# Second attention layer: query tile with four key tiles first, feed-forward products among its scores

## The edit

The slots are swapped, so that slot 0 has four key tiles (16 natural units, pairs 0 to 7) and slot 1 two (8 units, pairs 8 to 11). The two feed-forward products are issued after natural units 5 and 11 of slot 0; ScalarE copies their result out of the bank into a new tile, and VectorE adds it to the selected rows after pair 5 instead of ahead of pair 1. ScalarE, not VectorE, copies the second slot's stacked queries. Between pairs 0 to 3 two natural units of slot 1 are issued, where four were. The second slot's values are weighed into another bank (bank 2, the first of the natural scores), so it doesn't wait for the copy of the first. "shift 1" stands after pair 4, "sum 0" after pair 10, "context 0" after pair 11, "final 0" behind the last weighing.

```diff
--- before.py
+++ after.py
@@ -22,8 +22,8 @@
 B, S, D = 4, 512, 128
 TT = S // P
 SLOTS1 = 2
-QTILES = ((0, 3), (1, 2))
-SEL_FROM = ((0, 1), (3, 2))
+QTILES = ((3, 0), (2, 1))
+SEL_FROM = ((3, 2), (0, 1))
 H, HD = 16, 8
 G, GH = 4, 4
 GW = GH * HD
@@ -60,7 +60,7 @@
 RING = 6
 
 
-KEYS1 = (2, 4)
+KEYS1 = (4, 2)
 NATS = [(n, g, kv, 4 // KEYS1[n]) for n in range(SLOTS1) for g in range(G) for kv in range(0, GH, 4 // KEYS1[n])]
 NATS_OF = [[u for u, x in enumerate(NATS) if x[0] == n] for n in range(SLOTS1)]
 PAIRS = [(n, [((2 * k + a) % GH, k // 2) for a in range(2)]) for n in range(SLOTS1) for k in range(2 * KEYS1[n])]
@@ -70,7 +70,8 @@
 
 
 SMALL = ["qkv", "shift 0", "shift 1", "sum 0", "context 0", "final 0", "sum 1", "context 1", "final 1"]
-SMALL_AT = {3: ["shift 1"], 6: ["sum 0"], 7: ["context 0"], 8: ["final 0"]}
+SMALL_AT = {4: ["shift 1"], 10: ["sum 0"], 11: ["context 0"]}
+FFN_AFTER = {5: 0, 11: 1}
 
 
 def spans(*widths):
@@ -209,6 +210,7 @@
         xl1 = sb("xl1", [P, SLOTS1 * P], F32R)
         hid1 = hid_f[:, :, 0:SLOTS1 * P]
         rope_k, rot_k = (gate_b[:, 4 + n, 0:TT * GW].rearrange("p (t c) -> p t c", t=TT) for n in range(2))
+        ffn_s = sb("ffn_s", [P, SLOTS1 * P])
         vals1 = sb("vals1", [P, TT, GH * VW])
         rope_q, rot_q = (gate_b[:, 7, n * SLOTS1 * P:(n + 1) * SLOTS1 * P].rearrange("p (t c) -> p t c", t=SLOTS1)
                          for n in range(2))
@@ -260,6 +262,7 @@
         H_BANK, Y_BANK, S_BANK, PV_BANK, SHIFT_BANK, MISC = 0, 2, 3, 5, 6, 7
 
         PV1_BANK, SMALL_BANK, NAT_BANK, T_BANK = 0, 1, 2, 4
+        PV1_OF = (PV1_BANK, NAT_BANK)
         FFN_BANK = T_BANK + 3
 
         def bank(i):
@@ -511,6 +514,10 @@
                 act.wait_ge(f_full, f + 1)
                 nc.scalar.activation(hid1[:, f, :], bank(T_BANK + f)[:, 0:SLOTS1 * P], ACT.Relu, bias=b1_1[:, f:f + 1]
                                      ).then_inc(f_done, 1)
+            act.wait_ge(stack1_full, 4)
+            copy(q1_st[0:SPLIT, 1, :], ps[0:SPLIT, PV1_BANK, :]).then_inc(stack1_act, 1)
+            act.wait_ge(ffn_full, 1)
+            copy(ffn_s[:, :], bank(FFN_BANK)[:, 0:SLOTS1 * P]).then_inc(ffn_read, 1)
 
             def weighted(n):
 
@@ -518,7 +525,7 @@
                 if n:
 
                     act.wait_ge(small_full, SMALL.index("sum 0") + 1)
-                copy(pvs, bank(PV1_BANK)).then_inc(pvs_done, 1)
+                copy(pvs, bank(PV1_OF[n])).then_inc(pvs_done, 1)
 
             for q in range(NP1):
                 act.wait_ge(t1_full, q + 1)
@@ -852,25 +859,22 @@
                 maxima(u)
             shift_parts(0)
 
-            dve.wait_ge(stack1_full, 4)
-            v.tensor_copy(q1_st[0:SPLIT, 1, :], ps[0:SPLIT, PV1_BANK, :]).then_inc(stack1_dve, 1)
             small("shift 0")
-
-            dve.wait_ge(x2_ready, 1)
-            for n in range(SLOTS1):
-                ins = choose(x_sel[:, n, :], lambda i: x2[:, i, :], n)
-            link(ins)
-            dve.wait_ge(ffn_full, 1)
-            link(v.tensor_tensor(x_sel, bank(FFN_BANK)[:, 0:SLOTS1 * D].rearrange("p (n d) -> p n d", n=SLOTS1), x_sel, ALU.add))
-            v.tensor_copy(thr[:, 0, 0:1], x_sel[:, 0, 0:1]).then_inc(ffn_read, 1)
             for q in range(NP1):
-                for u in NATS_OF[1][4 * q:4 * q + 4]:
+                for u in NATS_OF[1][2 * q:2 * q + 2]:
                     maxima(u)
                 if q == 3:
                     shift_parts(1)
+                if q == 5:
+                    dve.wait_ge(x2_ready, 1)
+                    for n in range(SLOTS1):
+                        ins = choose(x_sel[:, n, :], lambda i: x2[:, i, :], n)
+                    link(ins)
+                    dve.wait_ge(ffn_read, 1)
+                    link(v.tensor_tensor(x_sel, ffn_s[:, :].rearrange("p (n d) -> p n d", n=SLOTS1), x_sel, ALU.add))
                 for what in SMALL_AT.get(q, []):
                     small(what)
-            for what in SMALL[-3:]:
+            for what in SMALL[-4:]:
                 small(what)
 
         @block.tensor
@@ -1216,11 +1220,9 @@
 
             def weigh1(q):
                 n, parts = PAIRS[q]
-                if n and q == FIRST_PAIR[n]:
-                    pe.wait_ge(pvs_done, n)
                 pe.wait_ge(exp1_done, q + 1)
                 for a, (kv, j) in enumerate(parts):
-                    ins = mm(ps[32 * kv:32 * kv + VW, PV1_BANK, :], vals1[:, j, kv * VW:(kv + 1) * VW],
+                    ins = mm(ps[32 * kv:32 * kv + VW, PV1_OF[n], :], vals1[:, j, kv * VW:(kv + 1) * VW],
                              prob1[q % PROBS][:, a * 512:(a + 1) * 512], start=j == 0, stop=j == KEYS1[n] - 1)
                 ins.then_inc(pv1_full, 1)
 
@@ -1237,29 +1239,30 @@
             pe.wait_ge(stack1_dve, 1)
             for u in NATS_OF[0]:
                 scores1(u)
-            for n in range(SLOTS1):
-                ins = ffn(n)
+                if u in FFN_AFTER:
+                    ins = ffn(FFN_AFTER[u])
             ins.then_inc(ffn_full, 1)
             small("shift 0")
             for q in range(NP1):
                 if q == FIRST_PAIR[PAIRS[q][0]]:
 
                     pe.wait_ge(small_read, SMALL.index(f"shift {PAIRS[q][0]}") + 1)
-                    pe.wait_ge(stack1_dve, 2)
+                    if q == 0:
+                        pe.wait_ge(stack1_act, 4)
                 scores1_t(q)
-                nats = NATS_OF[1][4 * q:4 * q + 4]
-                for u in nats[:2]:
+                nats = NATS_OF[1][2 * q:2 * q + 2]
+                for u in nats[:1]:
                     scores1(u)
                 if q >= 3 and q % 2:
                     weigh1(q - 3)
                     weigh1(q - 2)
-                for u in nats[2:]:
+                for u in nats[1:]:
                     scores1(u)
                 for what in SMALL_AT.get(q, []):
                     small(what)
             weigh1(NP1 - 2)
             weigh1(NP1 - 1)
-            for what in SMALL[-3:]:
+            for what in SMALL[-4:]:
                 small(what)
```

## What the kernel has to compute

```python
xn = _layernorm(x, axis=-1)
# attention: 16 query heads, 4 key/value heads, head size 8, causal
q = _apply_rope((x @ wq).reshape(Bx, Sx, 16, 8), cos, sin)
k = _apply_rope((x @ wk).reshape(Bx, Sx, 4, 8), cos, sin)
scores = jnp.einsum('bshd,bthd->bhst', q, k) * scale
scores = jnp.where(causal[None, None, :, :], scores, -jnp.inf)
out = jnp.einsum('bhst,bthd->bshd', jax.nn.softmax(scores, axis=-1), v).reshape(Bx, Sx, Dx) @ wo
# feed-forward with ternary weights
h = jax.nn.relu(jnp.einsum('bsd,fd->bsf', xn, _quantize(W1)) + b1)
ffn = jnp.einsum('bsf,df->bsd', h, _quantize(W2)) + b2
x = x + out + ffn
```

## The kernel as it stood

| what | value |
|---|---|
| time, median of 3 | 250.03 us (248.28 to 250.14) |
| time of the profiled execution | 248.08 us |
| its span, slowest core (core 3) | 246.3 us |
| spans of cores 0 to 7 | 241.4, 246.1, 243.4, 246.3, 242.5, 243.0, 243.4, 243.1 us |
| mean granted clock of cores 0 to 7 | 0.992, 0.964, 0.977, 0.951, 0.984, 0.977, 0.978, 0.977 |
| PE / DVE / ACT busy, core 3 | 226.4 / 107.5 / 132.7 us |

### Its profile

One profiled execution on the slowest core, in us unless ns is written; L12 is line 12 of the kernel. 1 busy time (PEld: TensorE's weight loads), 2 busy tenths in 40 slices (PEclk: granted clock), 3 DMA queues, 4 the chain that ended last, 5 costly groups with the idle time before them and its releaser, 6 DMA issues.

```text
span 246.3 us, 3092 instructions; the slowest of 8 cores (241.4 to 246.3 us)
## 1 busy us (share of the span) xinstructions
PE 226.4 (92%) x1132; PEld 148.1 (60%) x1132; DVE 107.5 (44%) x256; ACT 132.7 (54%) x199; POOL 44.6 (18%) x48
## 2 busy tenths in 40 slices
PE   8599998799999999999999999999898697878993
PEld 8448666476666666767667666675387444433522
DVE  2996551714437234153251431501246886761101
ACT  5516674866685676867767668573501501314360
POOL 6232022022404314033041240423200000000000
PEclk9857999999999999999999999999999999995697
DMA  6990593022063120218202202010000000000000
GB/s 120 329 327 27 158 233 83 3 86 85 0 176 102 66 85 3 85 48 199 98 0 85 74 14 85 3 43 3 0 0 0 3 0 0 0 0 0 4 11 11
DMA packets 7203, 16.29 MB, mean 66 GB/s; under 512 B 899, under 2 KB 1924, under 8 KB 6676
## 3 DMA queue, kind: packets, MB, share of 16 engines
q1 hardware_dynamic: 6724, 15.50, 21.0%
q10 hardware_dynamic: 464, 0.60, 1.2%
HBM read 15.93 MB, written 0.16 MB: 65 GB/s over the span
## 4 chain that ended last, share of the span: by engine, by line
PE 82%; DVE 11%; issue 3%; DMA 1%; ACT 1%; ACTq 0%
PE ps L954 23%; PE ps L939 6%; PE ps L1055 6%; PE ps L941 6%; PE ps L940 6%; PE ps L1043 4%; PE ps L1210 3%; PE ps L1223 3%; PE ps L1173 3%; PE ps L1019 2%; PE ps L1020 2%; DVE mx L821 2%; PE ps L1041 2%; PE ps L1029 2%; DMA x_in<-in_x 1%
## 5 line engine op out<-in xcount | busy, mean ns | idle before, releaser
L954 PE MATMUL ps<-hid_f,w_f 128*128 128x512 f32 x128 | 66.6, 606 | 2.5 <-issue 2.3
L430 ACT ACTIVATE hid_f<-ps,cols 128x512 f32<-128x512 f32 x64 | 42.5, 678 | 36.4 <-PE ps L941 36.4
L939 PE MATMUL ps<-xh_t,w_l 128*128 128x512 f32 x64 | 44.4, 693 | 0.0
L356 POOL TENSOR_TENSOR w_l<-w_f,w_h 128x512 fp32r<-128x512 f32 x16 | 20.9, 1305 | 124.6 <-ACT w_h L381 124.6
L419 ACT ACT_TABLE_LOAD x26 | 33.4, 1283 | 0.5
L722 DVE RECIPROCAL rs<-ps 96x8 f32<-96x8 f32 x12 | 2.4, 204 | 56.5 <-PE ps L1055 56.5
L954 PEld LDWEIGHTS ps<-hid_f,w_f 128*128 128x128 f32 x128 | 21.4, 190 | 8.8 <-issue 6.2
L941 PE MATMUL ps<-xl_t,w_h 128*128 128x512 f32 x64 | 25.7, 402 | 0.0
L940 PE MATMUL ps<-xh_t,w_h 128*128 128x512 f32 x64 | 25.7, 401 | 0.0
L1055 PEld LDWEIGHTS ps<-vals,prob 128*96 128x96 f32 x192 | 18.2, 165 | 6.1 <-issue 6.1
L939 PEld LDWEIGHTS ps<-xh_t,w_l 128*128 128x128 f32 x64 | 12.4, 193 | 13.2 <-issue 12.2
(11 more groups left out here) (222 smaller groups left out, 321.0 us busy)
## 6 DMA issues: line engine op xcount, KB each, us to landing
w_f<-in_w SPq DMA_DIRECT2D x32, 256.0 KB, 3.0
gate_b<-gates_scratch SPq DMA_DIRECT2D x4, 1024.0 KB, 7.4
cb<-in_c_b SPq DMA_DIRECT2D x1, 960.0 KB, 11.1
wts<-in_wts SPq DMA_DIRECT2D x1, 672.0 KB
turns<-in_c_rope SPq DMA_DIRECT2D x1, 512.0 KB, 12.3
x_in<-in_x SPq DMA_DIRECT2D x1, 256.0 KB, 3.7
wt_loc<-in_wt_loc ACTq DMA_DIRECT2D x1, 256.0 KB, 6.2
wt_cls<-in_wt_cls SPq DMA_DIRECT2D x1, 256.0 KB, 8.2
```

The source lines that it names most:

```text
L356: g.tensor_tensor(w1_l[:, e % 2, :], w1_f[:, e % WBUF, :], w1_h[:, e % 2, :].bitcast(F32), ALU.subtract).then_inc(w1_ready, 1)
L430: ins = nc.scalar.activation(hid_f[:, u % RING, :], bank(H_BANK + u % 2), ACT.Gelu, bias=b1[:, u:u + 1])
L939: mm(dst, w1_l[:, s % 2, fs], xh_t[:, :], start=True, stop=False)
L954: mm(bank(Y_BANK), w2_f[:, s % WBUF, f * P:(f + 1) * P], hid_f[:, u % RING, :], start=f == 0, stop=f == FC - 1).then_inc(chunk_done, 1)
```

## Measured

New time over old: 1.0094, so slower.

The change made the kernel slower: 251.19 us median against 249.83 us for the kernel before (17 executions each), a ratio of 1.0094 with a 95% interval of 1.0057 to 1.0131. The profiled execution took 250.40 us, with a span of 248.6 us on core 3. The mean span of a core is 245.5 us over the 17 executions of the kernel after, and 244.2 us over 19 later executions of the kernel before.

What follows compares the result with a forecast made beforehand. In the second layer no engine was taken as full: TensorE and VectorE's maxima alternate, and the clock counts as much. 250.0 less 2.1 us at full clock and 0.9 for fewer falls gave 247.0 us, range 243.5 to 250.5.

Steps and rivals of the forecast that it cites:

- The sum at full clock: Second layer: pair 3 ends 4.2 us earlier, less 1.8 for masks and 0.5 for transposes, about 0.2 back; net 2.1 us.
- sixteen units at 0.73: Second layer, natural scores of slot 0 standing alone before the pairs: 16 units would take 11.7 us.
- 2.5 us of feed-forward: Feed-forward between the natural units: VectorE runs dry before it ends, so 2.5 of its 3.0 us lie on the path.
- 2.0 us for the shift: TensorE's wait for shift 0, between the natural units and the first transposed pair, would cost about 2.0 us.
- 4.2 forecast: Second layer up to the end of pair 3: 218.5 us, where it was 222.7 with shift 1, 4.2 us earlier.
- 2.1 forecast: Eight pairs behind pair 3: eight more masks (1.8 us), shift 1's transposes (0.5), about 0.2 back from final 0.
- fewer falls: TensorE's clock: waits for shift 1 and the selection go, shift 0's stays; about 1 us gained, 0.9 in the sum.
- The strongest way to be slower: Long VectorE-bound stretch and shift 0's wait bring the fall to more cores: about 3 us more, 253 us; slower had 0.13.

## Afterwards

### Why the prediction was wrong

The prediction was 247.0 us (243.5 to 250.5), faster by 1.2%; measured were 251.19 us, slower by 0.9% (ratio 1.0094, 1.0057 to 1.0131).

**The main cause.** After the change TensorE's clock falls to half on most cores on the way to the first pair of transposed scores. Swapping the slots leaves sixteen natural units alone, each with a mask product of 256 columns in place of 512, waiting for VectorE's maxima. Before the change the granted clock between 197 and 221 us was 0.99 to 1.00 over the cores; after it, 0.79 up to 209 us and 0.73 behind it. With one more product of 512 columns behind each of those units (and a wait for the bank that it writes) the clock was 0.98 and 0.95 and the kernel took 245.4 us (two executions), 1.7% less than before the change and 5.8 us less than with it. With the mask of those units given twice, so that each had 512 mask columns again, no fall began within them on any of the eight cores, and the kernel took 247.6 us.

**The sum at full clock held.** The prediction put 16.2 us between the first natural and the first transposed scores (sixteen units at 0.73, 2.5 us of feed-forward, 2.0 us for the shift); a core that kept its clock took 15.9 us. It expected a net gain of 2.1 us at full clock. From the first natural scores to the end, the cores of the kernel before that kept their clock took 46.4 us, and with the added products they took 44.9 us: a gain of 1.5 us, with the cost of those products in it. They lengthen the way to the first transposed scores by 0.4 us (16.3 in place of 15.9 at full clock), so without them the gain is 1.9 us, by estimate. Its parts fit as well: up to the fifth pair it was 3.6 us less (26.9 to 23.4; 4.2 forecast), and from there to the end 2.1 us more (2.1 forecast).

**The term that failed was the clock's.** The prediction said that there would be fewer falls, since TensorE's wait for shift 1 (the transposes of the second slot's maxima) and VectorE's selection leave the path, and took 0.9 us of gain for it. The falls that it had in mind did go: cores 1 and 3 fell behind that wait before the change, and after it no core was below 1.00 between 225 and 237 us. But new ones came ahead of the first pair, and they cost more. On the profiled executions, from the first natural scores to the end of the span, the mean of the eight cores was 47.5 us before, 1.1 us above its full-clock cores, and is 48.9 us after, 4.0 us above the 44.9 us of the full-clock cores with the added products (as the change was made, every core fell somewhere). So the clock's cost rose by 2.9 us where it was to fall: -1.5 + 2.9 = +1.4 us, and a core's mean span rose by 1.3 us. The time is that of the slowest of eight, and a core that falls early does the natural scores, both feed-forward blocks (2.7 us in place of 1.5) and the first pairs at half clock: 20.4 us to the first pair in place of 15.9 on three of the eight cores.

**Why it wasn't seen.** The prediction read the falls of the kernel before as a matter of single waits, and counted waits. It priced a natural unit by VectorE's pace (0.73 us), which was right for the time, and didn't ask what TensorE does in it. The code had it: the mask product of a lone unit was 512 columns before and is 256 after. The strongest way to be slower was named in the prediction rightly in kind (the long stretch that VectorE bounds, with shift 0's wait, brings the fall to more cores) and given 0.13, at 253 us.

**The other part costs as well.** With the slots as before, and all else of the change, the kernel took 252.6 us (ratio 1.0151, 1.0059 to 1.0244). The clock fell right behind the wait for shift 0 (the transposes of the first slot's maxima) on most cores, and 1.2 us more were lost at full clock (47.6 us from the first natural scores to the end, 46.4 before). With the slots swapped but the feed-forward back behind the natural units it took 250.8 us (1.0083). The two don't add up: either is enough to bring the clock down on most cores, the swap within the units and the rest at the first pair. That the second fall comes of the feed-forward, no longer standing as 3.0 us of dense products right ahead of that wait, is argued and not shown.

The Trainium skill, in "TensorE: Matmul & The Clock Gate", section "A second HAM failure mode: psum-queue depth-cycling", tells of a kernel in which TensorE pauses briefly but often between groups of products as it cycles through banks, and its clock goes up and down. The trace agrees: two banks in turn, with no pause over 0.42 us between the units of core 3, and its clock at 0.50 from 203 to 209 us; on core 5 it was 0.50 from 202 to 205 us and 1.00 again from 206 us, within the same sixteen units.

### What to carry to other kernels

When a reordering leaves products of TensorE alone with an engine that paces them, compare what TensorE does in each step, not only how long the step takes: a lighter step at the same pace is more pause, and the clock may go. Dense work that seems to be in the way (here the feed-forward ahead of a wait) may be what keeps the clock, though that is argued here and not shown; look at the clock behind the wait when you move it. Read the granted clock of every core, since the slowest sets the time, and test with products whose result nobody reads before redesigning: if added work makes the kernel faster, the clock was the cost.

### What the runs showed of the hardware that was not expected

- Sixteen added products of 0.22 us each took the kernel from 251.2 to 245.4 us (two executions).
- The clock fell in the midst of the units, with no pause over 0.42 us between them on core 3 of the kernel after. Eight such units in the order of before didn't bring it down ahead of the first pair on six of eight cores.
- At half clock TensorE reads as busier: in the kernel after, from 197 to 209 us, it was busy for 11.32 of 12 us on core 2, whose mean clock there was 0.57, and for 9.79 of 12 on core 1 at 1.00, in the same stretch of the program. Its busy share doesn't tell lost clock from work.
- A fall among the pairs can last long: in the run with half the first slot's mask left out (and products with zeros of 32 rows in its place among the pairs), two cores stayed at 0.50 from about 209 to past 233 us, and ended 7 to 10 us behind cores 0 and 2.
